# Folding head-attention products on GpSimd and VectorE, and a new order of the small matmuls around the mixing layers

## The chip, the cores and the metric

The kernel runs on 8 cores of one Trainium2 chip, in one launch. Each core has five engines with instruction streams of their own: TensorE (PE, matrix products), VectorE (DVE), ScalarE (ACT), GpSimd (POOL) and SyncE (SP). The streams meet only at semaphores: an engine stops at a wait, and everything behind that wait in its stream waits too. The metric is the device time of one execution in microseconds (us), that of the slowest core.

## The reference

2048 rows of 128 numbers go through four residual layers. `_layernorm` stands ahead of each.

```python
x = x + attn_a(_layernorm(x))     # 16 heads of 8, softmax over all 2048 rows, rotary positions
x = x + ffn(_layernorm(x))
x = x + attn_b(_layernorm(x))
x = x + ffn(_layernorm(x))

# attn_b: attention among the 16 heads of one row
scores = einsum('bshd,bsgd->bshg', q, k) / sqrt(8)
context = einsum('bshg,bsgd->bshd', softmax(scores), v)
out = context @ W_out + b_out

# ffn: each row is mixed with the row before it
xr = mu_r * x + (1 - mu_r) * x_prev
xk = mu_k * x + (1 - mu_k) * x_prev
out = sigmoid(xr @ W_r.T) * (relu(xk @ W_k.T) ** 2 @ W_v.T)
```

## The kernel before

Each core computes 256 rows of the result ("own" rows), held as two tiles of 128 rows, t = 0 and t = 1. Since `ffn` looks one row back, each core also carries one or two rows ahead of its own, the "halo", on one partition (`xh`, `xnh`, `mv[:, QT]`). The first 126 us or so are the projections and `attn_a`; the change does not touch them. What follows is short dependent work on the two tiles: `ffn`, `attn_b`, `ffn`. All order is written out by hand: each engine's block issues its instructions in program order, and `wait_ge` and `then_inc` are the only ties.

**Layer norm and `ffn`.** VectorE adds the projection to `xa` (`project`), takes mean and variance (`moments`: BATCH_NORM_STATS2, then AGGREGATE), ScalarE takes the root (`deviation2`), VectorE normalises (`normal`, to `xn2`). TensorE turns the tile (`turn_own`, a transpose through `ident`), ScalarE copies it to `xT`, and TensorE's `mix(f)` makes keys, gates ("receptance") and values: `keys` of both tiles, `receptance` of both, then the values of both. VectorE squares the keys (`square`), ScalarE takes the tanh of the receptance, and VectorE's `mix(f, t)` joins both into the new `xa`. `keep_warm(n)` issues n matmuls of 512 columns whose result nobody reads; `stay_warm(layer, n, m)` issues n, waits for the variances of both tiles, and issues m. `WARM` holds n and m of each layer. In the first `ffn` the one-column receptance of the halo row stands behind `stay_warm(1, 4, 3)` in TensorE's stream.

**`attn_b`** cannot be a plain matmul, because each row has its own 16x16 score matrix. VectorE forms products q·k for every (d, head, other head) with 0-stride operands: `qk_products(t)` writes 8 slices (d = 0 to 7) of 256 columns to `prod[:, t]`, in two instructions of four slices each (`qk_first`, `qk_second`). TensorE sums the eight slices by multiplying each with the identity into one PSUM bank (`qk_summed`). VectorE subtracts the row's maximum (`below_max`), ScalarE takes exp to `he`. Then `v_first(t)` and `v_rest(t)` write the probability times v for every (other head g, head, d): 16 slices of 128 columns to `prod[:, 2 + t]`, eight by each instruction, and TensorE sums 16 slices with the identity (`hv_summed`). `divide_ctx(t)` divides by the sums of the exps; `head_sums(0)` is made on GpSimd by halving, `head_sums(1)` on VectorE. The halo row goes the same way on 16 partitions, its steps named `t_...`, mostly on GpSimd: `t_query`, `t_scores`, then `t_limit` on VectorE, exp on ScalarE, `t_values` on GpSimd, `t_output` on VectorE.

Tiles share memory, so the profile names them by the buffer that holds them: `prod` reads as `probs`, `he` as `kst`, `q_sb` and `he0` as `kf`, `relu`, `act2`, `gate`, `mixed` and `ctx_t` as `xnT`, `xn2` as `xn`.

Of the kernel before, what the change touches and what calls it, by code (L numbers as in the profile page):

```python
# [20 lines left out]
P = 128  # L21
# [25 lines left out]
WARM = (5, (4, 3), (0, 2), (4, 3))  # L47
WARM_COPY = 2
HALO = 2
# [9 lines left out]
QK_HALF = HD // 2  # L59
HV_HALF = H // 2  # L60
# [99 lines left out]
def build(nc, x_in, xh_in, table_in, w_early_in, w_late_in, cols_in, const_in, dmask_in, ones_in, sel_in, out):  # L160
    with ExitStack() as ctx:
# [3 lines left out]
        def sem(name):  # L165
            return ctx.enter_context(nc.semaphore(name))
# [118 lines left out]
        rows_filled, h_row_copied, h_summed = map(sem, ("rows_filled", "h_row_copied", "h_summed"))  # L285
        sel_loaded = sem("sel_loaded")
# [45 lines left out]
        def bank(n, a=0, b=CHUNK):  # L332
            return psum[:, n, a:b]
# [98 lines left out]
        def _(pool):  # L432
# [156 lines left out]

            t_query()  # L590
            t_scores()
            head_sums(0)
            t_values()
# [230 lines left out]
        def _(dve):  # L824
# [226 lines left out]
            def square(f, t):  # L1051
# [3 lines left out]
                dve.wait_ge(key_ready, QT * f + t + 1)  # L1055
                dve.tensor_scalar(relu[:, a:b], keys, 0.0, None, ALU.max).then_inc(relu_ready, 1)
                dve.wait_ge(relu_ready, QT * f + t + 1)
# [41 lines left out]
            for t in range(QT):  # L1099
                mix(0, t)  # L1100
                moments(2, t)
# [59 lines left out]

            qk_products(0)
# [12 lines left out]
            t_output()  # L1175
# [19 lines left out]
        def _(pe):  # L1195
# [346 lines left out]
            def mix(f):  # L1542
                for t in range(QT):
                    a, b = (t * P + (HALO if t > 0 or f > 0 else 0), HALO + (t + 1) * P)
                    pe.wait_ge(xT_ready, QT * 2 * f + t + 1)
                    to = bank(KEY_BANK[t], 0, b - a)
                    pe.matmul(to, w_mu[:, 2, :], xT[:, 1 + a:1 + b], start=True, stop=False)
                    pe.matmul(to, w_mu[:, 3, :], xT[:, a:b], start=False, stop=True).then_inc(key_ready, 1)
                for t in range(QT):
                    receptance(OWN0 + t * P, P, bank(GATE_BANK[t], 0, P)).then_inc(r_ready, 1)  # L1550
                for t in range(QT):
                    at = HALO + t * P
                    pe.wait_ge(act2_ready, QT * f + t + 1)
                    pe.matmul(bank(VAL_BANK[t], 0, P), act2[:, at:at + P], late(WVAL_T), start=True,
                              stop=True).then_inc(val_ready, 1)
                if f == 0:
                    pe.wait_ge(gate_ready, QT)
                    pe.matmul(psum[0:1, GATE_BANK[1], 0:P], act2[:, HALO - 1:HALO], late(WVAL_T), start=True,
                              stop=True).then_inc(valh_ready, 1)
# [13 lines left out]
            mix(0)  # L1573
# [26 lines left out]
            project_halo()  # L1600
            for t in range(QT):
                for d in range(HD):
                    if d == 0:
                        pe.wait_ge(qk_first, t + 1)
                    if d == QK_HALF:
                        pe.wait_ge(qk_second, t + 1)
                    last = pe.matmul(bank(SCORE_BANK[t], 0, H * H), ident, prod[:, t, d * H * H:(d + 1) * H * H],  # L1607
                                     start=(d == 0), stop=(d == HD - 1))
                last.then_inc(qk_summed, 1)
# [10 lines left out]
            for t in range(QT):  # L1620
                for g in range(H):
                    if g == 0:
                        pe.wait_ge(hv_first, t + 1)
                    if g == HV_HALF:
                        pe.wait_ge(hv_second, t + 1)
                    last = pe.matmul(bank(SUM_BANK[t], 0, P), ident, prod[:, 2 + t, g * P:(g + 1) * P],  # L1626
                                     start=(g == 0), stop=(g == H - 1))
                last.then_inc(hv_summed, 1)
            turn_ctx(0)
# [11 lines left out]
            pe.wait_ge(xTh_ready, 3)  # L1641
            mix(1)
# [112 lines left out]
```

## Time and profile before

| | us |
|---|---|
| device time, median of 3 runs | 174.71 (173.4 to 176.8) |
| the profiled execution's own time | 173.89 |
| span of its slowest core (core 2), first to last instruction | 172.1 |
| spans of the eight cores | 169.3 to 172.1 |
| busy on core 2: TensorE, VectorE, ScalarE, GpSimd | 156.5, 127.4, 117.8, 65.3 |
| share of the chain of waits on core 2: TensorE, ScalarE, VectorE | 78%, 11%, 6% |

The span is 1.8 us shorter than the execution's time; that remainder lies before the first and after the last instruction. The rows below come from the profile's page, which is of core 2, and from the trace of core 0 of the same execution, on which TensorE's granted clock stood at full speed to the end of its work. An fp32 matmul leaves two records, so "x32" of such a form is 16 matmuls.

### The profile page before, as it was taken

How to read it: one execution, taken by the hardware profiler on the slowest of the kernel's cores; microseconds unless marked ns; L12 is line 12 of the kernel's file. 1: busy time of each engine (PE TensorE's matmuls, PEld its weight loads, DVE VectorE, ACT ScalarE, POOL GpSimd, SP SyncE). 2: the span in 40 equal slices, each digit the busy share in tenths (PEclk: the TensorE clock that was granted, in tenths of full speed). 3: DMA queues.
4: the chain of work that ended last, by engine and by line, in shares of the span. 5: the costliest groups of instructions: out<-in, count | busy, mean ns of one | idle time of the engine just before them, and what ended most of it. 6: DMA issues, size and time to landing. Idle time of an engine off the chain costs nothing.

```text
span 172.1 us, 3714 instructions; the slowest of 8 cores (169.3 to 172.1 us)
## 1 busy us (share of the span) xinstructions
PE 156.5 (91%) x1371; PEld 76.7 (45%) x1371; DVE 127.4 (74%) x251; ACT 117.8 (68%) x243; POOL 65.3 (38%) x139
## 2 busy tenths in 40 slices
PE   7999899986999999999999999998989999689882
PEld 2346453432433343343333333323446558589551
DVE  2789789896899979989999989980055875393363
ACT  3496775469998987988989979899575552122251
POOL 8948679580443155345643522010000026312000
PEclk9999999999999999999999999999999969969999
DMA  6980025555444531022201200000000000000001
GB/s 119 211 271 27 0 66 146 73 61 68 68 57 69 69 53 17 6 27 23 24 10 16 27 2 2 4 0 4 0 0 4 0 0 0 0 0 4 0 0 32
DMA packets 5033, 6.70 MB, mean 39 GB/s; under 512 B 1930, under 2 KB 3100, under 8 KB 5012
## 3 DMA queue, kind: packets, MB, share of 16 engines
q1 hardware_dynamic: 3448, 5.09, 13.9%
q0 software_dynamic: 1568, 1.38, 7.6%
q8 instruction: 11, 0.18, 0.5%
q14 instruction: 6, 0.05, 0.1%
HBM read 3.38 MB, written 0.33 MB: 22 GB/s over the span
## 4 chain that ended last, share of the span: by engine, by line
PE 78%; ACT 11%; DVE 6%; issue 4%; DVEq 0%
PE psum L1447 17%; PE psum L1393 11%; PE psum L1430 10%; PE psum L1626 5%; ACT probs L729 5%; PE psum L1200 5%; PE psum L1607 4%; PE psum L1256 2%; PE psum L1504 2%; ACT probs L651 2%; PE psum L1412 2%; PE psum L1282 2%; PE psum L1236 2%; PE psum L1237 1%; DVE mpart L967 1%
## 5 line engine op out<-in xcount | busy, mean ns | idle before, releaser
L967 DVE TENSOR_REDUCE mpart<-psum 128x1 f32<-128x1024 f32 x64 | 76.0, 1219 | 8.8 <-PE psum L1393 8.8
L729 ACT ACTIVATE probs<-psum 128x512 f32<-128x512 f32 x128 | 69.6, 596 | 8.2 <-PE psum L1430 5.6
L1447 PE MATMUL psum<-probs,v 128*32 128x256 f32 x512 | 40.0, 390 | 1.1 <-ACT acc_sb L737 1.1
L1430 PE MATMUL psum<-qmx,kst 50*128 50x256 bf16 x256 | 25.0, 270 | 3.0 <-ACT probs L729 1.8
L1393 PE MATMUL psum<-kst,qst 50*128 50x512 bf16 x128 | 25.0, 386 | 0.3
L379 POOL DMA_DIRECT2D kst<-k_parts x42 | 24.5, 591 | 0.3 <-POOL k_parts L465 0.3
L489 POOL CAST nmax_p<-nmax 128x4 bf16<-128x4 f32 x16 | 3.2, 202 | 50.1 <-DVE nmax L974 50.1
L1393 PEld LDWEIGHTS psum<-kst,qst 50*128 50x128 bf16 x128 | 6.1, 92 | 25.1 <-issue 21.9
L1447 PEld LDWEIGHTS psum<-probs,v 128*32 128x32 f32 x512 | 10.8, 108 | 14.1 <-issue 9.9
L1430 PEld LDWEIGHTS psum<-qmx,kst 50*128 50x128 bf16 x256 | 9.6, 93 | 12.6 <-ACT probs L729 8.2
L1200 PE MATMUL psum<-acc_sb 128*128 128x512 bf16 x30 | 10.0, 460 | 1.5 <-DVE acc_sb L902 1.2
L1626 PE MATMUL psum<-probs,const 128*128 128x128 f32 x64 | 9.0, 313 | 2.1 <-DVE probs L1126 2.1
L600 ACT ACT_TABLE_LOAD x8 | 10.3, 1283 | 0.9 <-PEq L1749 0.7
L1626 PEld LDWEIGHTS psum<-probs,const 128*128 128x128 f32 x64 | 8.9, 227 | 2.5 <-DVE probs L1126 2.5
L982 DVE TENSOR_REDUCE o_sum<-psum 128x36 f32<-128x72 f32 x8 | 1.9, 233 | 9.6 <-PE psum L1456 9.3
L1504 PE MATMUL psum<-kst 114*128 114x512 bf16 x27 | 7.3, 381 | 0.8 <-DVE mv L1038 0.8
L720 ACT CAST qmx<-psum 114x256 bf16<-114x256 f32 x16 | 6.0, 373 | 2.9 <-PE psum L1415 2.0
L533 POOL TENSOR_TENSOR xa<-xa,w_late 128x256 f32<-128x256 f32 x1 | 0.7, 725 | 17.1 <-DVE xnh L1029 17.1
L1607 PE MATMUL psum<-probs,const 128*128 128x256 f32 x32 | 7.2, 382 | 0.0
L1607 PEld LDWEIGHTS psum<-probs,const 128*128 128x128 f32 x32 | 6.0, 190 | 1.7 <-issue 1.0
L444 POOL TENSOR_SCALAR probs<-x,rstd,shift 128x128 f32<-128x128 f32 x11 | 5.0, 470 | 3.1 <-DVE shift L843 3.0
L828 DVE BATCH_NORM_STATS2 stats<-x 128x6 f32<-128x128 f32 x16 | 3.5, 280 | 3.1 <-DMA x<-in_x 3.1
(206 smaller groups left out, 220.0 us busy)
## 6 DMA issues: line engine op xcount, KB each, us to landing
x<-in_x SPq DMA_DIRECT2D x4, 256.0 KB, 5.3
w_late<-in_w_late SPq DMA_DIRECT2D x1, 832.0 KB, 6.5
kst<-k_parts SPq DMA_DIRECT2D x14, 48.0 KB
kst<-k_parts POOLq DMA_DIRECT2D x14, 48.0 KB, 2.7
kst<-k_parts SPq DMA_DIRECT2D x14, 32.0 KB
kst<-k_parts POOLq DMA_DIRECT2D x14, 32.0 KB, 2.7
qst<-q_scratch SPq DMA_DIRECT2D x2, 168.0 KB
qst<-q_scratch SPq DMA_DIRECT2D x2, 112.0 KB
```

What stands on the lines that cost most here:

```text
L379: queue.dma_start(kst[a + first:a + first + n * HD, h, :], k_parts[h * HD:(h + 1) * HD, part, half].rearrange("r n t -> r (n t)").unsqueez ...
L600: act.activation(warm[:, n:n + 1], eps[:], func)
L720: act.copy(qmx[0:ALL_ROWS, h % 2, :], psum[0:ALL_ROWS, n % SLOTS, 0:OWN]).then_inc(ring_taken, 1)
L729: act.activation(probs[:, (h // 2) % 2, h % 2, KT_ITEM * g:KT_ITEM * (g + 1), :].rearrange("p t n -> p (t n)"), bank(n % SLOTS), ACT.Exp, ...
L967: dve.tensor_reduce(mpart[:, h % 2, qt, n:n + 1], max_banks(use), AX_X, ALU.max).then_inc(max_taken, 1)
L1200: pe.matmul(to, warm_rows[:, 0:to.shape[0]], warm_rows[:], start=True, stop=True)
L1393: last = pe.matmul(max_banks(use)[:, half * CHUNK:(half + 1) * CHUNK], qst[a:b, h, qt * P:(qt + 1) * P], kst[a:b, h, n * CHUNK:(n + 1) * C ...
L1430: last = pe.matmul(bank((first + half) % SLOTS)[:, k * OWN:(k + 1) * OWN], kst[a:b, h, t * P:(t + 1) * P], qmx[a:b, h % 2, :], start=True, ...
L1447: last = pe.matmul(acc_strips(pair)[STRIP * s:STRIP * (s + 1), :], v32[:, t, 2 * pair + e, :], probs[:, pair % 2, e, t, :], start=(it == 0 ...
L1504: pe.matmul(bank(7), kst[0:ALL_ROWS, 1, 0:P], kst[0:ALL_ROWS, 1, 0:CHUNK], start=True, stop=True)
L1607: last = pe.matmul(bank(SCORE_BANK[t], 0, H * H), ident, prod[:, t, d * H * H:(d + 1) * H * H], start=(d == 0), stop=(d == HD - 1))
L1626: last = pe.matmul(bank(SUM_BANK[t], 0, P), ident, prod[:, 2 + t, g * P:(g + 1) * P], start=(g == 0), stop=(g == H - 1))
```

## The change

Four things change, all behind `attn_a`.

1. **Scores.** Slices 6 and 7 of `prod[:, t]` are added onto slices 4 and 5 by one elementwise addition of 512 columns (`qk_fold`), on GpSimd for t = 0 and on VectorE for t = 1. TensorE sums 6 slices per tile instead of 8.
2. **Head sums of tile 1.** GpSimd adds slices 6 and 7 onto 4 and 5 (`fold_half`, 256 columns), VectorE adds slices 12 to 15 onto 8 to 11 (`fold_rest`, 512 columns). TensorE sums 10 slices instead of 16. Tile 0 keeps its 16.
3. **Order on VectorE, GpSimd and TensorE in `attn_b`.** VectorE issues `v_first(0)` ahead of `below_max(1)`, `t_limit` ahead of `v_rest(0)`, `t_output` ahead of `head_sums(1)`, and inverts both sums ahead of both divisions; GpSimd does `t_values` ahead of `head_sums(0)`; TensorE does the halo's two small products one place earlier.
4. **Order in both `ffn` layers.** The halo's receptance stands behind one idle matmul instead of seven, without a wait for the variances; `WARM` goes from (4, 3) to (1, 3) and, in the last layer, from (4, 3) to (3, 3). `mix` becomes `keys_of`, `gates_of`, `values_of`, issued as keys 0, keys 1, gates 0, values 0, gates 1, values 1. VectorE finishes both tiles' new `xa` before it takes the moments of either.

The diff, cut to its core:

```diff
-WARM = (5, (4, 3), (0, 2), (4, 3))
+WARM = (5, (1, 3), (0, 2), (3, 3))
-QK_HALF = HD // 2
-HV_HALF = H // 2
+QK_HALF, QK_SLICES = HD // 2, 6
+HV_HALF, HV_QUARTER = H // 2, H // 4
...
+        def qk_fold(t):
+            a, b, c = (n * H * H for n in (QK_HALF, QK_SLICES, HD))
+            return prod[:, t, a:b], prod[:, t, a:b], prod[:, t, b:c]
+        def hv_fold(t, a, b):
+            n = (b - a) // 2 * P
+            return (prod[:, 2 + t, a * P:a * P + n], prod[:, 2 + t, a * P:a * P + n],
+                    prod[:, 2 + t, a * P + n:b * P])
...
 # gpsimd
+            def fold_scores(t):
+                pool.wait_ge(qk_second, t + 1)
+                pool.tensor_tensor(*qk_fold(t), ALU.add).then_inc(qk_folded[t], 1)
+            def fold_half():
+                pool.wait_ge(hv_first, 2)
+                pool.tensor_tensor(*hv_fold(1, HV_QUARTER, HV_HALF), ALU.add).then_inc(hv_half_folded, 1)
+            fold_scores(0)
             t_query()
             t_scores()
+            t_values()
+            fold_half()
             head_sums(0)
-            t_values()
...
 # vector
             for t in range(QT):
                 mix(0, t)
+            for t in range(QT):
                 moments(2, t)
...
-                dve.wait_ge(h_rsum_ready, t + 1)
+                dve.wait_ge(h_rsum_ready, QT)
...
             below_max(0)
+            fold_scores(1)
+            v_first(0)
             below_max(1)
-            v_first(0)
+            t_limit()
             v_rest(0)
             v_first(1)
-            t_limit()
             v_rest(1)
+            fold_rest()
+            t_output()
             head_sums(1)
+            invert_sums(1)
             invert_sums(0)
-            invert_sums(1)
             divide_ctx(0)
-            t_output()
             divide_ctx(1)
...
 # tensor
             turn_halo(1)
-            stay_warm(1, *WARM[1])
+            keep_warm(WARM[1][0])
             pe.wait_ge(w_mu_ready, 4)
             pe.wait_ge(xTh_ready, 1)
             receptance(OWN0 - 1, 1, psum[0:1, 5, 0:P]).then_inc(rh_ready, 1)
+            keep_warm(WARM[1][1])
             turn_own(1)
...
-            mix(0)
+            keys_of(0, 0)
+            keys_of(0, 1)
+            gates_of(0)
+            values_of(0, 0)
+            gates_of(1)
+            values_of(0, 1)
...
+            for t in range(QT):
+                pe.wait_ge(qk_first, t + 1)
+                sum_scores(t, range(QK_HALF))
+                pe.wait_ge(qk_folded[t], 1)
+                sum_scores(t, range(QK_HALF, QK_SLICES)).then_inc(qk_summed, 1)
...
+            pe.wait_ge(hv_first, 2)
+            sum_heads(1, range(HV_QUARTER))
+            pe.wait_ge(hv_half_folded, 1)
+            sum_heads(1, range(HV_QUARTER, HV_QUARTER + 2))
+            pe.wait_ge(hv_rest_folded, 1)
+            sum_heads(1, range(HV_HALF, H - HV_QUARTER), end=True).then_inc(hv_summed, 1)
             pe.wait_ge(t_ctx_ready, 1)
             pe.matmul(bank(5, 0, 1), t_ctx[:], ...).then_inc(t_col_ready, 1)
-            project_ctx(0)
+            turn_ctx(0)
             pe.wait_ge(t_col_copied, 1)
             pe.matmul(psum[0:1, 5, 0:P], t_ctxT[:], late(WOUT), ...).then_inc(t_proj_ready, 1)
+            project_ctx(0)
             turn_ctx(1)
             project_ctx(1)
```

TensorE's stream where the first `ffn` begins, before, and then as changed (kst rows are the idle matmuls; w_mu,xT with one row is the halo's receptance):

```order
L1526 MATMUL psum<-const,xnh 128x2
L1504 MATMUL psum<-kst 128x512 x7
L1539 MATMUL psum<-w_mu,xT 1x128 x2
L1499 MATMUL psum<-const,xn 128x128 x2
L1504 MATMUL psum<-kst 128x512 x2
```

```order
L1561 MATMUL psum<-const,xnh 128x2
L1539 MATMUL psum<-kst 128x512
L1574 MATMUL psum<-w_mu,xT 1x128 x2
L1539 MATMUL psum<-kst 128x512 x3
L1534 MATMUL psum<-const,xn 128x128 x2
L1539 MATMUL psum<-kst 128x512 x2
```

The halo's receptance moved ahead of three idle matmuls, and three idle matmuls are gone.

VectorE's stream in `attn_b`, from the last products of q and k to the divisions, before:

```order
L1113 TENSOR_TENSOR probs<-kf,psum 128x1024
L1118 TENSOR_REDUCE h_nmax<-psum 128x16
L1120 TENSOR_TENSOR kf<-psum,h_nmax 128x256
L1118 TENSOR_REDUCE h_nmax<-psum 128x16
L1120 TENSOR_TENSOR kf<-psum,h_nmax 128x256
L1126 TENSOR_TENSOR probs<-kst,psum 128x1024
L1129 TENSOR_TENSOR probs<-kst,psum 128x1024
L1126 TENSOR_TENSOR probs<-kst,psum 128x1024
L1137 TENSOR_REDUCE t_max<-t_s 16x1
L1139 TENSOR_SCALAR t_bias<-t_max 16x1
L1129 TENSOR_TENSOR probs<-kst,psum 128x1024
L1132 TENSOR_REDUCE h_sum<-kst 128x16
```

And as changed:

```order
L1143 TENSOR_REDUCE h_nmax<-psum 128x16
L1145 TENSOR_TENSOR kf<-psum,h_nmax 128x256
L1189 TENSOR_TENSOR probs<-probs 128x512
L1151 TENSOR_TENSOR probs<-kst,psum 128x1024
L1143 TENSOR_REDUCE h_nmax<-psum 128x16
L1145 TENSOR_TENSOR kf<-psum,h_nmax 128x256
L1162 TENSOR_REDUCE t_max<-t_s 16x1
L1164 TENSOR_SCALAR t_bias<-t_max 16x1
L1154 TENSOR_TENSOR probs<-kst,psum 128x1024
L1151 TENSOR_TENSOR probs<-kst,psum 128x1024
L1154 TENSOR_TENSOR probs<-kst,psum 128x1024
L1193 TENSOR_TENSOR probs<-probs 128x512
```

The first v product of tile 0 moved ahead of the second maximum, and two rows of 512 columns are new, the folds.

GpSimd's stream in `attn_b` from the halo row's scores on (L547, later L560, are halvings, on t_prod for the halo row and on kst for the sums of the exps of tile 0), before:

```order
L547 TENSOR_TENSOR t_s<-t_prod 16x16
L547 TENSOR_TENSOR kst<-kst 128x128
L547 TENSOR_TENSOR kst<-kst 128x16x4
L547 TENSOR_TENSOR kst<-kst 128x16x2
L547 TENSOR_TENSOR h_sum<-kst 128x16
L584 TENSOR_TENSOR t_prod<-t_qkv,t_e 16x128
```

And as changed:

```order
L560 TENSOR_TENSOR t_s<-t_prod 16x16
L597 TENSOR_TENSOR t_prod<-t_qkv,t_e 16x128
L560 TENSOR_TENSOR t_prod<-t_prod 16x8x8
L560 TENSOR_TENSOR t_prod<-t_prod 16x8x4
L560 TENSOR_TENSOR t_prod<-t_prod 16x8x2
L560 TENSOR_TENSOR t_o<-t_prod 16x8
L609 TENSOR_TENSOR probs<-probs 128x256
L560 TENSOR_TENSOR kst<-kst 128x128
L560 TENSOR_TENSOR kst<-kst 128x16x4
L560 TENSOR_TENSOR kst<-kst 128x16x2
L560 TENSOR_TENSOR h_sum<-kst 128x16
```

The fold of 256 columns is new, and the halvings of kst, which stood right behind t_s, now come last. The other fold of GpSimd, 512 columns, stands ahead of `t_query`.
## Rows read from the trace of the kernel before

**Rows 1.** Span and mean granted clock of three cores

```profile
core 0: 169.9 us, clock 1.000
...
core 2: 172.1 us, clock 0.980
...
core 4: 170.9 us, clock 0.990
```

**Rows 2.** The chain that ended last, core 2: start, length, head sums

```profile
151.39 9.04 PE psum L1626 x64
```

**Rows 3.** The same piece of the chain on core 0

```profile
150.88 7.41 PE psum L1626 x64
```

**Rows 4.** Core 2 from 152 to 153 us: stretch, busy by engine, granted clock (PEclk)

```profile
152.00:153.00 1.00, 1.00 (x7) 1.00 (x7) 1.00 (x2) 0.00 (x0) 0.00 (x0) 0.50 0.00 0
```

**Rows 5.** Timeline of core 0, first `ffn`: start, length, engine, line, form

```profile
130.84 0.35 DVE L1048 TENSOR_SCALAR xn<-xa,mv,rstd 128x128 f32<-128x128 f32 x1
131.08 0.60 PE L1539 MATMUL psum<-w_mu,xT 128*1 128x128 f32 x4
...
132.32 0.46 PE L1547 MATMUL psum<-xT,w_mu 128*128 128x130 f32 x2
...
134.72 0.38 PE L1558 MATMUL psum<-w_late,xnT 128*1 128x128 f32 x2
...
137.86 0.35 DVE L1048 TENSOR_SCALAR xn<-xa,mv,rstd 128x128 f32<-128x128 f32 x1
...
138.16 0.43 PE L1499 MATMUL psum<-const,xn 128*128 128x128 f32 x2
```

**Rows 6.** Timeline of core 0, last `ffn`: tile 1 normalised, first keys

```profile
163.29 0.35 DVE L1048 TENSOR_SCALAR xn<-xa,mv,rstd 128x128 f32<-128x128 f32 x1
...
164.29 0.39 PE L1547 MATMUL psum<-xT,w_mu 128*128 128x128 f32 x2
```

**Rows 7.** Timeline of core 0: products of q and k, score sums, maxima

```profile
139.82 1.22 DVE L1112 TENSOR_TENSOR probs<-kf,psum 128x1024 f32<-128x1024 f32 x1 [0.16 <-ACT kf L795]
...
140.96 1.21 DVE L1113 TENSOR_TENSOR probs<-kf,psum 128x1024 f32<-128x1024 f32 x1
...
141.61 7.17 PE L1607 MATMUL psum<-probs,const 128*128 128x256 f32 x32
...
145.37 0.43 DVE L1118 TENSOR_REDUCE h_nmax<-psum 128x16 f32<-128x256 f32 x1 [0.93 <-PE psum L1607]
...
148.82 0.42 DVE L1118 TENSOR_REDUCE h_nmax<-psum 128x16 f32<-128x256 f32 x1 [2.57 <-PE psum L1607]
```

**Rows 8.** Additions by form, busy us and mean ns: GpSimd 512 columns, then 256

```profile
L461 POOL TENSOR_TENSOR probs<-kf,k_parts 128x512 f32<-128x512 f32 x4 | 4.6, 1155 | 1.1 <-ACT k_parts L619 1.1
...
L533 POOL TENSOR_TENSOR xa<-xa,w_late 128x256 f32<-128x256 f32 x1 | 0.7, 725 | 17.1 <-DVE xnh L1029 17.1
```

**Rows 9.** Additions of VectorE by form, 512 columns

```profile
L862 DVE TENSOR_TENSOR kf<-probs,psum 128x512 f32<-128x512 f32 x4 | 2.8, 688 | 0.1
```

**Rows 10.** Line 908 alone: ns min/median/max, first and last start

```profile
L908 DVE TENSOR_SCALAR probs<-x,rstd,shift x3: 340/1028/1223, 5.4 to 6.6; 128x128 f32<-128x128 f32 x3
```

**Rows 11.** Timeline of core 0, the halo row on GpSimd: scores ready; values

```profile
146.07 0.21 POOL L547 TENSOR_TENSOR t_s<-t_prod 16x16 f32<-16x16 f32 x1
...
153.85 0.40 POOL L584 TENSOR_TENSOR t_prod<-t_qkv,t_e 16x128 f32<-16x128 f32 x1 [5.60 <-ACT t_e L804]
...
155.50 0.20 POOL L547 TENSOR_TENSOR t_o<-t_prod 16x8 f32<-16x8 f32 x1
```

**Rows 12.** Timeline of core 0: first v product, last division, halo's and tile 1's new x

```profile
149.62 1.21 DVE L1126 TENSOR_TENSOR probs<-kst,psum 128x1024 f32<-128x1024 f32 x1
...
158.33 0.29 DVE L1158 TENSOR_TENSOR xnT<-psum,h_rsum 128x128 f32<-128x128 f32 x1 [2.26 <-PE psum L1626]
...
160.03 0.28 DVE L1179 TENSOR_TENSOR xh<-psum,xh 1x128 f32<-1x128 f32 x1 [1.41 <-PE psum L1634]
...
161.50 0.27 DVE L1082 TENSOR_TENSOR xa<-psum,xa 128x128 f32<-128x128 f32 x1
```

More of the change, by code:

```diff
@@ L1540, in receptance, with keys_of, gates_of, values_of @@
                 return last
[L1542 to L1559, printed above, removed]
+            def keys_of(f, t):
+                a, b = (t * P + (HALO if t > 0 or f > 0 else 0), HALO + (t + 1) * P)
+                pe.wait_ge(xT_ready, QT * 2 * f + t + 1)
+                if (f, t) == (1, 0):
+                    pe.wait_ge(xTh_ready, 3)
+                to = bank(KEY_BANK[t], 0, b - a)
+                pe.matmul(to, w_mu[:, 2, :], xT[:, 1 + a:1 + b], start=True, stop=False)
+                pe.matmul(to, w_mu[:, 3, :], xT[:, a:b], start=False, stop=True).then_inc(key_ready, 1)
+            def gates_of(t):
+                receptance(OWN0 + t * P, P, bank(GATE_BANK[t], 0, P)).then_inc(r_ready, 1)
+            def values_of(f, t):
+                at = HALO + t * P
+                pe.wait_ge(act2_ready, QT * f + t + 1)
+                pe.matmul(bank(VAL_BANK[t], 0, P), act2[:, at:at + P], late(WVAL_T), start=True,
+                          stop=True).then_inc(val_ready, 1)
             turn_halo(1)
-            stay_warm(1, *WARM[1])
+            keep_warm(WARM[1][0])
             pe.wait_ge(w_mu_ready, 4)
@@ L1571, in qkv_bias @@
                 pe.matmul(to, ones, late(BQKV_ROW, 3)[0:1, at:at + n], start=True, stop=False)
-            mix(0)
+            keys_of(0, 0)
[4 more added lines that the diff above has]
+            values_of(0, 1)
+            pe.wait_ge(gate_ready, QT)
+            pe.matmul(psum[0:1, GATE_BANK[1], 0:P], act2[:, HALO - 1:HALO], late(WVAL_T), start=True,
+                      stop=True).then_inc(valh_ready, 1)
             ones_row = v32[0:1, 0:P // H, :, HD]
@@ L1600, in _, with sum_scores, sum_heads @@
             project_halo()
-            for t in range(QT):
[L1602 to L1609, printed above, removed]
+            def sum_scores(t, slices):
+                for d in slices:
+                    last = pe.matmul(bank(SCORE_BANK[t], 0, H * H), ident, prod[:, t, d * H * H:(d + 1) * H * H],
+                                     start=(d == 0), stop=(d == QK_SLICES - 1))
+                return last
+            def sum_heads(t, slices, end=False):
+                for g in slices:
+                    last = pe.matmul(bank(SUM_BANK[t], 0, P), ident, prod[:, 2 + t, g * P:(g + 1) * P],
+                                     start=(g == 0), stop=(end and g == slices[-1]))
+                return last
+            for t in range(QT):
+                pe.wait_ge(qk_first, t + 1)
+                sum_scores(t, range(QK_HALF))
+                pe.wait_ge(qk_folded[t], 1)
+                sum_scores(t, range(QK_HALF, QK_SLICES)).then_inc(qk_summed, 1)
             def turn_ctx(t):
@@ L1618, in project_ctx @@
                           stop=True).then_inc(proj_ready, 1)
[L1620 to L1629, printed above, removed]
+            pe.wait_ge(hv_first, 1)
+            sum_heads(0, range(HV_HALF))
+            pe.wait_ge(hv_second, 1)
+            sum_heads(0, range(HV_HALF, H), end=True).then_inc(hv_summed, 1)
+            pe.wait_ge(hv_first, 2)
[4 more added lines that the diff above has]
+            sum_heads(1, range(HV_HALF, H - HV_QUARTER), end=True).then_inc(hv_summed, 1)
             pe.wait_ge(t_ctx_ready, 1)
             pe.matmul(bank(5, 0, 1), t_ctx[:], v32[0:H, 0, 0, HD:VW], start=True, stop=True).then_inc(t_col_ready, 1)
-            project_ctx(0)
+            turn_ctx(0)
             pe.wait_ge(t_col_copied, 1)
             pe.matmul(psum[0:1, 5, 0:P], t_ctxT[:], late(WOUT), start=True, stop=True).then_inc(t_proj_ready, 1)
+            project_ctx(0)
             turn_ctx(1)
```

21 lines of the change are left out of this document (17 added, 4 removed).

## The prediction

> **What bounds the kernel now.** I read first the spans of the cores, then the chain of waits, then the timeline of a core whose clock never fell. The spans [rows 1] show what sets the metric: core 0 needs 169.9 us at full clock, cores 4 and 2 need 170.9 and 172.1 with a mean granted clock of 0.99 and 0.98. Core 2's head sums take 9.04 us, core 0's take 7.41 [rows 2, 3], and in that stretch core 2 was granted 0.50, the 1.2 GHz level [rows 4]: 1.63 us lost, after TensorE had stood idle while VectorE made the first v product. The chain is TensorE for 78%. That does not mean that TensorE is at its peak in the part that changes: from 126 us on three engines hand two tiles to each other, and the reader is to see where TensorE works without a break (score sums, 7.17 us for 16 slices; head sums, 7.41 us for 32) [rows 3, 7] and where it waits for VectorE (2.1 us between the end of the score sums at 148.8 and the head sums at 150.88).
>
> All times below are core 0's.
>
> **A. First ffn, to the first keys.** Tile 1 is normalised from 130.84, but TensorE is still in its idle matmuls and starts the halo's receptance at 131.08, the turns behind it; keys start at 132.32 [rows 5], 1.48 after the start of the normalising. In the last ffn nothing stands in the way, and there it takes 164.29 − 163.29 = 1.00 [rows 6]. The change clears the way (one idle matmul, halo, three idle ones, done before 130.8): keys at 131.84, **0.48 earlier**. Bounds 0.3 to 0.5.
>
> **B. First ffn, keys to the turn of the next layer.** From keys to the turn at 138.16 TensorE has no gap to give: 5.84 us of its own work [rows 5], all of which stays. The halo's value product at 134.72 waits for ScalarE's second gate; with values 0 ahead of gates 1 that gate is ready one value matmul later, 7.41/32 = 0.23 [rows 3], of which some 0.1 is there anyway. So 0.48 − 0.13 = **0.35** is left when TensorE turns the next layer's tiles. VectorE must keep up: its normalising of tile 1 starts at 137.86 before [rows 5], and by the new order (both x first, while ScalarE still loads its table) gains more, some 0.65. So the moments' new place costs nothing and earns nothing, as TensorE is later. If VectorE were late instead, up to 0.3 would go.
>
> **C. Score sums.** One slice of 256 columns costs 7.17/16 = 0.45 [rows 7]. Four slices fewer are 1.79. For tile 0 the fold must be back when TensorE has done its first four slices, at 141.61 − 0.35 + 1.79 = 143.05. The second products end at 142.17 − 0.35 = 141.82 [rows 7]; an addition of 512 columns on GpSimd takes 1.16 [rows 8], so 143.0 to 143.1; by doubling the 256-column row it would be 1.45 and 143.3 [rows 8]. I take a stall of 0.15 (the first row has the same width), bounds 0.05 to 0.3. What GpSimd's fold delays is the halo's t_query behind it, by some 0.4: t_s, 146.28 before [rows 11], comes at about 146.7, and nobody asks for it before 147.6. For tile 1 VectorE takes the maximum first: 145.37 − 0.35 − 2 × 0.45 + 0.15 = 144.27, both steps 0.80 (148.82 to 149.62) [rows 7, 12], the fold 0.69 [rows 9], done at 145.8. TensorE, from 144.1, has done four slices at 145.9. It fits by 0.1; a miss of up to 0.5 is a rival below. The second maximum starts at 148.82 − 0.35 − 1.79 + 0.15 = 146.83, **1.99 earlier**.
>
> **D. Head sums.** Now the order counts. v_first(0) no longer stands behind the second maximum: it starts at 144.27 + 0.80 + 0.65 = 145.7 instead of 149.62 [rows 12]. Then, on VectorE: maximum 1 from 146.85, 0.80; t_limit, two tiny operations, 0.25; three products at a spacing of 1.14 [rows 7], to 151.35; fold_rest 0.69 and its wait, to 152.1; t_output, head_sums(1) and two inversions, five short operations at about the 0.29 of a division [rows 12], 1.4 in all, hence the divisions at about 153.5 and 153.8. TensorE: eight slices from 146.9; second products of tile 0 at 149.1; from there 8 + 10 slices at 0.23 = 4.2, to 153.35. Its three waits fit: fold_half starts when v_first(1) is done (150.3) or t_values is done (its exp at about 148.6 plus 1.85 by 153.85 to 155.70 [rows 11], so 150.5), takes 0.73 [rows 8], and is needed at 152.0; fold_rest at 152.1 is needed at 152.4. head_sums(0) ends at about 152.8 on GpSimd; the first inversion to need it is at 153.2. So both engines end together, VectorE a little later: the last division at 153.8 instead of 158.33 [rows 12], **4.5 earlier**, of which 1.99 is C, 1.4 the six slices, and the rest the 2.1 us of waiting, less what VectorE's longer queue costs.
>
> **E. Division to the new x.** The halo's x is added at 160.03, 1.70 after the last division, tile 1's at 161.50 [rows 12]; VectorE goes from one to the other without a gap. With the halo's two matmuls one place earlier, its chain no longer waits for project_ctx(0), and t_col is copied while tile 0 is turned: division 0 ends at 153.8, the turn and the halo's projection follow, 0.7 in all, so the halo's x comes at 154.5 and tile 1's at 156.0, **5.5 earlier**. The bound from below is no gain here, 5.2 to 4.5 if divisions slip.
>
> **F. Last ffn.** Values 0 start one pair of receptances earlier, 2 × 0.23; squares and the tanh allow 0.3 of it. VectorE's last steps follow. One idle matmul fewer is covered by the wait for the halo's x. **0.3**, bounds 0 to 0.4.
>
> Sum: 5.5 + 0.3 = 5.8 us on a core at full clock. Core 4 gives 170.9 − 5.8 = 165.1. Core 2 gives 172.1 − 5.8 − 1.63 = 164.7, if the clock holds in the head sums; its idle time ahead of them is now under 0.5 us in one piece. With core 4 slowest and the 1.8 us outside the span (173.89 − 172.1): 166.9. The profiled execution is 0.8 below the median of the runs shown (174.71); some of that is which core met the low clock, so I put **167.4**.
>
> **A rule of the skill against the folds.** Three VectorE instructions of one form took 340 to 1223 ns [rows 10], while GpSimd was writing its fills: VectorE does wait for GpSimd at times. The Trainium skill, SBUF — State Buffer, "SBUF: two separate sides", says that the two share a port pair under an exclusive lock, taken by a VectorE op with two SBUF inputs against a GpSimd op that reads SBUF, and that the loser blocks for the whole instruction. The products read PSUM for one input, the new folds do not. By that rule the first rival below is what comes.
>
> **Rivals.**
> 1. *VectorE's folds wait for GpSimd, or miss by their own length.* fold_scores(1) runs while GpSimd does t_query and t_scores (pieces of 0.2 to 0.5), fold_rest while it does head_sums(0) or waits. For: [rows 10], and margins of 0.1 and 0.3 in C and D. Against: gaps between GpSimd's pieces. Price 0.4 + 0.5, with the GpSimd fold at its upper bound 0.15: 168.4. Chance 0.2.
> 2. *The low clock comes back.* TensorE loses idle matmuls, 3 in the first ffn, and waits in pieces. One core that gets 1.2 GHz for a stretch like core 2's pays 1.63 [rows 2, 3] more; 169.0. For: two cores of eight had it before. Against: the 2.1 us idle that went ahead of it is gone. Chance 0.17.
> 3. *The folds do not shorten anything*, because VectorE, with two folds more (1.4 us), is the bound of both sums: then the 3.2 us of slices saved go, the reordering stays, 170.6. For: D ends on VectorE. Against: its 2.1 us of waiting before the first v product is larger than both folds. Chance 0.05.
> 4. *Slower than before.* The mechanism is the clock of 2 for the whole tail: less TensorE work from 141 to 166 keeps it at 1.2 GHz. Each stretch costs about 1.6; with four of them the gain is used up, with five it is 168 + 8 = 175 to 176. Against: score and head sums remain solid work of 5 and 6 us. Chance 0.02.
>
> **Chances.** Forecast 0.56, rivals 0.20, 0.17, 0.05, 0.02. About 2% is what a measurement of this kernel can tell from no change; 171.2 is 2% below. Faster by over 2%: 0.94; within: 0.04; slower: 0.02. The range goes from 165.8 (no core at the low clock, bounds of A to F on the good side) to 169.6 (rival 2 included).
>
> **What the new profile would show.** On a full-clock core: keys of the first ffn 1.0 after the start of tile 1's normalising (A); the turns of the next layer bound by TensorE (B); two score sums of 6 slices, with a gap of 0.15 before the fifth (C); v_first(0) ahead of the second maximum and some 4 us earlier; the last division ending on VectorE, not on TensorE (D); the halo's x about 0.7 after the division (E). Wrong it would be if the GpSimd fold took 2 us, if a VectorE fold showed 1.2 instead of 0.69, or if a half-clock stretch lay in the head sums.

## The result, and the profile after

The changed kernel takes **169.44 us** (median of 4 runs, 168.95 to 169.85) against 175.75 (173.4 to 177.23) for the kernel before on the same chip: ratio 0.972, 95% interval 0.9672 to 0.9769. So it is faster by 2.8%. The forecast was 167.4, from 174.71 before, which is a ratio of 0.958, with a range up to 169.6, which is 0.971: the time is 2.0 us above the forecast and just inside the range, the ratio of 0.972 just outside it. Ratios and intervals rest on fast runs alone, since some executions of any kernel here fall into a slower state; medians are of all runs. The profiled execution took 169.03 us. The cores of the changed kernel, span and mean granted clock:

```profile
core 0: 164.1 us, clock 1.000
core 1: 166.8 us, clock 0.980
core 2: 164.6 us, clock 0.990
core 3: 166.8 us, clock 0.980
core 4: 163.9 us, clock 1.000
core 5: 167.2 us, clock 0.969
core 6: 163.8 us, clock 1.000
core 7: 166.2 us, clock 0.990
```

Against [rows 1] core 0 is 5.8 us shorter, the very sum of the forecast, but the slowest core is not where the forecast had it: five cores were granted less than full clock now, three of them 166.8 us or more. There are two questions: is core 0's 5.8 what the steps said, and what happened to cores 1, 3 and 5?

To compare steps, all times are taken from the same event of each core, the start of the last output sum of the attention before (`o_sum`; 126.50 us on core 0 before, 125.87 after). 0.6 of core 0's 5.8 is thus an earlier arrival, which the edits do not touch. From that event on, cores at full clock agree within 0.02 us (after: cores 0, 4 and 6):

| us after the last o_sum | before | after | gain | forecast |
|---|---|---|---|---|
| keys of the first ffn (A) | 5.82 | 5.35 | 0.47 | 0.48 |
| first q-k product (B) | 13.32 | 13.07 | 0.25 | 0.35 |
| first maximum | 18.87 | 17.99 | 0.88 | 1.10 |
| second maximum (C) | 22.32 | 21.03 | 1.29 | 1.99 |
| first v product | 23.12 | 19.73 | 3.39 | 3.9 |
| last division (D) | 31.83 | 27.82 | 4.0 | 4.5 |
| halo's x (E) | 33.54 | 28.71 | 4.8 | 5.5 |
| last new x (F) | 41.10 | 36.01 | 5.1 | 5.8 |

(The first maximum's 1.10 is 145.37 less 144.27 of step C.) So at full clock the change gives 5.1, not 5.8, and all of the missing 0.7 is lost by the second maximum. The timeline of core 0 of the changed kernel, which answers to [rows 5, 7, 11, 12] (start, length, engine, line, form, idle before and its releaser), from the last o_sum to the last new x:

```profile
125.87 0.23 DVE L1005 TENSOR_REDUCE o_sum<-psum 128x36 f32<-128x72 f32 x1 [4.06 <-PE psum L1491]
...
131.22 0.39 PE L1583 MATMUL psum<-xT,w_mu 128*128 128x130 f32 x2
...
133.84 0.38 PE L1615 MATMUL psum<-w_late,xnT 128*1 128x128 f32 x2
...
134.15 2.01 PE L1606 MATMUL psum<-w_late,v 1*128 1x256 f32 x6
...
136.09 0.81 PE L1623 MATMUL psum<-w_late,v 1*128 1x256 f32 x2
...
141.37 1.27 POOL L605 TENSOR_TENSOR probs<-probs 128x512 f32<-128x512 f32 x1 [1.29 <-DVE probs L1138]
...
143.86 0.42 DVE L1143 TENSOR_REDUCE h_nmax<-psum 128x16 f32<-128x256 f32 x1 [0.31 <-PE psum L1646]
...
144.66 1.01 DVE L1189 TENSOR_TENSOR probs<-probs 128x512 f32<-128x512 f32 x1
...
145.20 0.95 POOL L560 TENSOR_TENSOR t_prod<-t_prod 16x64 f32<-16x64 f32 x2
...
145.60 1.21 DVE L1151 TENSOR_TENSOR probs<-kst,psum 128x1024 f32<-128x1024 f32 x1
145.73 1.13 PE L1646 MATMUL psum<-probs,const 128*128 128x256 f32 x4 [0.18 <-DVE probs L1189]
...
146.86 2.05 PE L1652 MATMUL psum<-probs,const 128*128 128x128 f32 x16
146.90 0.42 DVE L1143 TENSOR_REDUCE h_nmax<-psum 128x16 f32<-128x256 f32 x1
...
149.20 4.29 PE L1652 MATMUL psum<-probs,const 128*128 128x128 f32 x36 [0.29 <-DVE probs L1154]
...
151.09 1.67 POOL L560 TENSOR_TENSOR kst<-kst 128x128 f32<-128x128 f32 x3
151.44 0.69 DVE L1193 TENSOR_TENSOR probs<-probs 128x512 f32<-128x512 f32 x1
...
153.48 0.49 DVE L1183 TENSOR_TENSOR xnT<-psum,h_rsum 128x128 f32<-128x128 f32 x2
...
154.57 0.28 DVE L1214 TENSOR_TENSOR xh<-psum,xh 1x128 f32<-1x128 f32 x1 [0.60 <-PE psum L1685]
...
161.87 0.29 DVE L1091 SCALAR_TENSOR_TENSOR xa<-xnT,xa 128x128 f32<-128x128 f32 x1
```

The score fold of VectorE, L1189, takes 1.01 us, not the 0.69 of [rows 9], and TensorE's last four score matmuls wait for it. Beside it GpSimd's two halvings of the halo row take 0.95. The wait of 2.1 us ahead of the head sums is gone: they follow the score sums at once (146.86), with 0.29 of waiting in their middle. The two divisions start at 153.48, when the head sums end (149.20 + 4.29): both engines end together, as forecast.

Now core 5, TensorE's rows of the same stretch, and its granted clock by microsecond (stretch; busy share and count of PE, PEld, DVE, ACT, POOL; clock; DMA):

```profile
134.87 2.01 PE L1606 MATMUL psum<-w_late,v 1*128 1x256 f32 x6
136.81 1.22 PE L1623 MATMUL psum<-w_late,v 1*128 1x256 f32 x2
...
140.07 1.91 PE L1630 MATMUL psum<-w_late,xT 128*128 128x256 f32 x4
141.78 1.06 PE L1633 MATMUL psum<-w_late,xT 128*128 128x128 f32 x4
```

```profile
136.00:137.00 1.00, 1.00 (x4) 0.32 (x3) 0.73 (x4) 0.40 (x3) 0.00 (x0) 1.00 0.00 0
137.00:138.00 1.00, 1.00 (x3) 0.36 (x4) 0.92 (x5) 0.00 (x0) 0.00 (x0) 0.53 0.00 0
...
143.00:144.00 1.00, 0.65 (x3) 0.13 (x2) 1.00 (x2) 0.92 (x2) 0.11 (x1) 0.56 0.00 0
144.00:145.00 1.00, 1.00 (x5) 0.59 (x4) 1.00 (x2) 0.99 (x3) 1.00 (x1) 1.00 0.00 0
```

Core 5 ends 38.35 after its o_sum against 36.00 at full clock: **2.35 us lost**. Cores 1 and 3 lose 2.2 in the same place (136.4 to 143.2), core 7 1.5 and core 2 0.8 in a stretch half as long. Before, the same place held a fall on cores 2 and 4 alone (138.4 to 141.8 and 137.4 to 140.8), besides the one in core 2's head sums [rows 4], which has indeed gone.

### The profile page after: what moved, and what is told of

It reads as the page before. It is cut to its first block, busy times and chain, and to the rows that moved or that the text cites. A ratio compares the mean times of both kernels' runs of the same rounds, so it can differ in the third digit from the quotient of the medians.

```text
span 167.2 us, 3670 instructions; the slowest of 8 cores (163.8 to 167.2 us)
## 1 busy us (share of the span) xinstructions
PE 154.1 (92%) x1347; PEld 73.3 (44%) x1347; DVE 128.5 (77%) x253; ACT 117.8 (70%) x243; POOL 67.9 (41%) x141
## 4 chain that ended last, share of the span: by engine, by line
PE 67%; ACT 10%; DVE 9%; issue 4%; POOL 4%; DMA 4%; SPq 2%; DVEq 0%; POOLq 0%
PE psum L1482 18%; PE psum L1428 11%; PE psum L1465 11%; ACT probs L752 5%; DMA x<-in_x 4%; PE psum L1646 3%; PE psum L1652 3%; PE psum L1539 2%; PE psum L1235 2%; PE psum L1447 2%; PE psum L1291 2%; PE psum L1317 2%; DVE mpart L990 1%; POOL k_parts L478 1%; POOL probs L474 1%
## 5 line engine op out<-in xcount | busy, mean ns | idle before, releaser
L1235 PE MATMUL psum<-acc_sb 128*128 128x512 bf16 x30 | 9.4, 435 | 1.5 <-DVE acc_sb L925 1.2
L1652 PE MATMUL psum<-probs,const 128*128 128x128 f32 x52 | 6.3, 279 | 0.3 <-DVE probs L1154 0.3
L1652 PEld LDWEIGHTS psum<-probs,const 128*128 128x128 f32 x52 | 6.0, 192 | 0.9 <-DVE probs L1154 0.4
L1646 PE MATMUL psum<-probs,const 128*128 128x256 f32 x24 | 5.6, 388 | 0.0
L478 POOL TENSOR_TENSOR k_parts<-probs,k_parts 128x512 bf16<-128x512 f32 x4 | 4.6, 1157 | 1.5 <-ACT k_parts L646 1.5
```

Of the source, the lines that this page charges most:

```text
L478: pool.tensor_tensor(parts_of(2, c), rest[:, c % 2, :], parts_of(1, c), ALU.subtract).then_inc(k_low, 1)
L1235: pe.matmul(to, warm_rows[:, 0:to.shape[0]], warm_rows[:], start=True, stop=True)
```

## The experiments

Each "falls" figure is the number of cores of eight whose mean clock over the run was 0.98 or less, averaged over all runs under 180 us. On the cores looked at, 0.98 is two stretches like these anywhere in the run and 0.99 is one. It is 1.6 to 2.6 for the kernel before (four sets of runs) and 3.5 for the changed one (four runs).

**1 and 2. Each half alone.** Of the changed kernel, the first and the last ffn as before; of the kernel before, only these two as in the changed one:

```diff
-WARM = (5, (1, 3), (0, 2), (3, 3))     # experiment 1; the reverse in experiment 2
+WARM = (5, (4, 3), (0, 2), (4, 3))
...
-            keep_warm(WARM[1][0])
+            stay_warm(1, *WARM[1])
...
-            keys_of(0, 0)
-            ...
-            values_of(0, 1)
+            mix(0)
```

> The changed kernel with part 4 undone: both ffn layers, the idle matmuls and the place of the moments are those of the kernel before; folds and order in attn_b are the new ones. Theory A (the order and the idle matmuls of part 4 bring TensorE to 1.2 GHz from about 136.5 us on): the clocks are like those of the kernel before, at most 2 or 3 cores at 0.98 to 0.99 in a run, none with two low stretches in a row around 137 to 143; against the kernel before it gains 1.3 us (scores) + 2.7 (head sums) + 0.8 (division to new x) = 4.8 us, which is more than the folds gave inside the changed kernel on its slowest cores. Theory B (the low stretches are chance and lie in both kernels alike): as many low cores as in the changed kernel (4 to 6 per run), gain 4 us at most.

> The kernel before with part 4 alone: idle matmuls, halo's receptance, order of the small matmuls and moments in both ffn layers; attn_b as before. Theory A: 4 to 6 cores of a run have low stretches after 136 us, two in a row on some, and the time is the same as before or slower by 0.5 to 2 us, although a core at full clock gains 0.3 + 0.3 = 0.6 us. Theory B: clocks as before, 0.5 us faster.

Measured: folds and new order alone 169.82 us (169.2 to 170.29), ratio 0.9685 (0.961 to 0.976), falls 1.8; ffn part alone 176.03 (173.73 to 177.28) against 176.19 for the kernel before beside it, ratio 1.0091 (1.0009 to 1.0173), falls 3.9 against 1.6. At full clock experiment 1 ends 36.33 after the o_sum, experiment 2 40.92. So the folds with the new order are worth 4.8 of the 5.1; the ffn part is worth 0.3 on top of them and 0.2 alone. By itself it does not make the kernel faster: the medians are the same, and the ratio of 1.009 rests on three runs. More cores fall, which fits theory A; but theory A also wanted no two stretches in a row without the ffn part, and in experiment 1's profiled run core 1 is at the low clock from 137.9 to 144.7, and three more cores have one stretch. The falls do not need the ffn part.

**3. Idle matmuls put back** ahead of the turns of the first ffn:

```diff
-WARM = (5, (1, 3), (0, 2), (3, 3))
+WARM = (5, (1, 6), (0, 2), (3, 3))
```

> The changed kernel with WARM[1] = (1, 6): the three idle matmuls that were removed ahead of the first ffn stand again, behind the halo's receptance. It costs a full-clock core about 3 x 0.22 = 0.65 us less the slack, so 0.5. If the missing idle matmuls bring the low clock (theory A1), most cores are at 0.99 or above and the slowest core gains 1.5 to 2.5 us net. If the order of the small matmuls does (A2), clocks stay as in the changed kernel and it is 0.5 us slower.

Measured: 169.33 (167.99 to 170.03), ratio 0.9639 (0.9548 to 0.973), falls 1.2. It costs 0.17 at full clock (36.18), not the 0.5 expected, and the run is as long as that of the changed kernel. Fewer cores have two stretches, but in its profiled run three cores still show two in a row at 137 and three show one. More idle work does not cure the falls.

**4 and 5. The bias matmuls with full rows.** The one-row operand is replaced by the 128x128 identity against all rows of the bias constant, in the changed kernel (4) and in the one before (5):

```diff
-                pe.matmul(to, ones, late(BQKV_ROW, 3)[0:1, at:at + n], start=True, stop=False)
+                pe.matmul(to, ones, late(BQKV_ROW, 3)[:, at:at + n], start=True, stop=False)
...
-                qkv_bias(bank(QK_BANK[t], 0, 2 * P), ones_row, 0, 2 * P)
+                qkv_bias(bank(QK_BANK[t], 0, 2 * P), ident, 0, 2 * P)
```

> The changed kernel, with the four bias matmuls ahead of attn_b (2.0 us and 0.8 us of the timeline, one row of weights each) made with the 128x128 identity and all 128 rows of the bias tile, same columns and same result. Theory C (what goes ahead of the fall are these one-row matmuls, in which most of the array stands still though the record says busy): the low stretches from 136.5 us on disappear or become rare, and the slowest core falls from 167 to 164.5 us, 2 to 2.7 us faster than the changed kernel. If only idle time counts and not rows, clocks and time stay as in the changed kernel.

> The kernel before with nothing but the bias matmuls made with the identity. If the one-row matmuls are what goes ahead of the low clock at 137 to 144 us (theory C), the stretches there are gone and only those in the head sums, behind 2.1 us of idle TensorE, are left: slowest core 170 to 171.5 us, 0.5 to 1.5 us faster than the kernel before, since it lost less there than the changed kernel did. Then the change at full clock is worth the difference to the changed kernel with the identity (166.7), 5 to 6 us. If theory C is wrong, it equals the kernel before.

Measured: (4) **166.71 us** (166.29 to 167.0), ratio 0.9511 (0.9438 to 0.9583), falls 0; (5) 173.6 (171.99 to 174.73), ratio 0.9984 (0.995 to 1.0018), falls 0.8. Three cores of (4), the slowest among them (the others have 163.5 to 164.5 at 1.000), and the two instructions on its core 0:

```profile
core 0: 164.4 us, clock 0.999
...
core 4: 165.2 us, clock 0.990
core 5: 163.5 us, clock 1.000
...
```

```profile
134.72 1.88 PE L1606 MATMUL psum<-w_late,const 128*128 128x256 f32 x6
...
136.53 0.70 PE L1622 MATMUL psum<-w_late,const 128*128 128x256 f32 x2
```

No core falls at 137 to 144 any more (core 4's 0.990 is at 42 to 46 us, in the attention before). The same columns, with 128 rows of weights instead of one, are even a little shorter, 1.88 and 0.70 against 2.01 and 0.81; of the 2.7 us between the changed kernel and (4), 0.33 comes from the path at full clock (35.67), the rest from the falls. In the profiled run of (5) no core falls at 137, where two did before, and two cores fall behind the 2.1 us of idle ahead of the head sums (151 to 154). The 0.5 to 1.5 us expected of (5) did not come by its ratio. That one-row matmuls go ahead of these falls, and that the falls go when the rows are filled, is shown: none of the 56 cores in the profiled runs of experiments 4 to 9 and 11, whose first q-k products start anywhere from 12.55 to 13.30 after the o_sum, falls there. The edit fills the rows of both operands at once; which of the two matters, and what in the chip counts them so, is open.

**6. GpSimd kept still** in kernel 4 until VectorE's score fold is done:

```diff
             fold_scores(0)
+            pool.wait_ge(qk_folded[1], 1)
             t_query()
```

> The changed kernel with identity bias, and GpSimd holds its t_query back until VectorE's score fold of tile 1 is done. Theory L (VectorE's fold with two SBUF inputs and GpSimd's additions block one another): the fold takes 0.69 us instead of 1.02, and the second maximum comes 0.3 us earlier. Theory S (it is the fold's own length on these addresses): it stays at 1.0. As t_s then comes some 2 us later, t_limit makes VectorE wait and the whole is slower by 1 to 1.8 us in either case; the row decides, not the time.

```profile
144.55 0.68 DVE L1190 TENSOR_TENSOR probs<-probs 128x512 f32<-128x512 f32 x1
...
146.45 0.42 DVE L1144 TENSOR_REDUCE h_nmax<-psum 128x16 f32<-128x256 f32 x1
...
148.62 0.21 POOL L560 TENSOR_TENSOR t_s<-t_prod 16x16 f32<-16x16 f32 x1
...
148.86 0.16 DVE L1163 TENSOR_REDUCE t_max<-t_s 16x1 f32<-16x16 f32 x1 [1.52 <-POOL t_s L560]
```

The fold is back at 0.68 us and the second maximum 0.34 earlier (20.36 against 20.70). The halo's scores are now late, VectorE waits 1.52 for them, the end comes 1.27 later at full clock (36.94), and the run is 169.06 (167.47 to 170.38), ratio 0.9696 (0.9622 to 0.9771). So the 0.34 is GpSimd's presence; this wait is no cure.

**7. Kernel 4 without the ffn part** (the diff of experiment 1 on it):

> The changed kernel with identity bias and part 4 undone (both ffn layers as before). Without the low clock part 4 should be worth what the timeline of core 0 shows: 0.3 at the next layer's turn and 0.3 at the end, so this kernel is 0.5 to 0.7 us slower than the changed one with the identity. If part 4 is worth nothing at full clock, it is the same.

Measured: 167.49 (166.92 to 168.02), ratio 0.9633 (0.9595 to 0.9671), falls 0, 36.29 at full clock. With the clock out of the way the ffn part is worth 0.6 us at full clock and 0.8 in the run.

**8. Both score folds on GpSimd**, the halo's limit one product later on VectorE, in kernel 4:

```diff
             fold_scores(0)
+            fold_scores(1)          # GpSimd
...
-            fold_scores(1)          # VectorE
...
-            t_limit()
             v_rest(0)
+            t_limit()
```

> The changed kernel with identity bias, with both score folds on GpSimd (tile 1's behind tile 0's) and t_limit one product later. Tile 1's fold is then ready at 144.8 on the time axis of core 0, before TensorE asks at 145.2, and VectorE is rid of 1.0 us. If VectorE's queue is what ends the head sums, and its fold is what TensorE waits for, it gains 0.4 to 0.9 us. If the halo row (t_s 1.2 us later on GpSimd) takes the place of the wait, it is the same or up to 0.5 slower.

```profile
143.68 1.27 POOL L605 TENSOR_TENSOR probs<-probs 128x512 f32<-128x512 f32 x1 [0.99 <-DVE probs L1139]
...
151.10 0.72 POOL L609 TENSOR_TENSOR probs<-probs 128x256 f32<-128x256 f32 x1
151.12 1.67 DVE L1194 TENSOR_TENSOR probs<-probs 128x512 f32<-128x512 f32 x1
...
151.88 0.71 PE L1651 MATMUL psum<-probs,const 128*128 128x128 f32 x4 [0.37 <-POOL probs L609]
```

Measured: 167.52 (167.15 to 168.7), ratio 0.9647 (0.9599 to 0.9695). VectorE's last v product comes 0.4 earlier (23.61 against 24.01), but GpSimd, later with the halo row, makes TensorE wait 0.37 for `fold_half`. Its addition now starts just ahead of VectorE's `fold_rest`, which takes 1.67 instead of 0.69: VectorE was 0.4 early and is 0.6 late behind it, and the end comes 0.6 later (36.28). The block has moved from one fold to the other.

**9. No score fold for tile 1**, TensorE sums its eight slices, in kernel 4:

```diff
             below_max(0)
-            fold_scores(1)
             v_first(0)
```

> The identity kernel with VectorE's score fold of tile 1 dropped: TensorE sums all eight slices of tile 1 instead of six; everything else stays. Theory (the fold, blocked to 1.02 us beside GpSimd, eats most of what it saves): two slices cost TensorE 2 x 0.45 = 0.90, the fold's wait of 0.3 for TensorE goes, so the second maximum comes 0.6 later; VectorE starts v_first(0) 1.0 earlier, and its products end some 0.4 earlier or at the same time; GpSimd's halo steps get shorter by their share of the blocking. TensorE ends the head sums 0.0 to 0.6 later, the run is 166.7 to 167.3 us. Rival (the fold pays in full even when it takes 1.02): the last division comes 0.9 later and the run is 167.6 us or more. Third: the fold does not pay at all, VectorE is the bound of the head sums, and the run is 166.0 to 166.4.

```profile
145.02 0.62 POOL L560 TENSOR_TENSOR t_prod<-t_prod 16x64 f32<-16x64 f32 x2
145.12 1.22 DVE L1151 TENSOR_TENSOR probs<-kst,psum 128x1024 f32<-128x1024 f32 x1 [0.55 <-ACT kst L831]
```

Measured: 167.22 (166.86 to 168.35), ratio 0.9534 (0.9465 to 0.9602). The first v product is 0.30 earlier, the second maximum, the last v product and the end 0.41 later (21.11, 24.42, 36.09). The v product that reads PSUM runs at its 1.22 beside GpSimd, whose two halvings are back at 0.62. So the blocked fold of tile 1 is worth 0.41 of the 0.90 that its two slices cost TensorE; neither the full 0.9 nor nothing. The run came out as the first theory had it, 0.5 us longer than kernel 4's.

**10. The old order of values and gates** in both ffns of the changed kernel (bias of one row):

```diff
             gates_of(0)
-            values_of(0, 0)
             gates_of(1)
+            values_of(0, 0)
             values_of(0, 1)
```

> The changed kernel (bias matmuls of one row) with the value matmuls of tile 0 put back behind the gates of tile 1, in the first and in the last ffn. By the steps of the prediction: the last ffn's squares and gates of tile 0 wait for one pair of receptances more, 0.2 to 0.3 us later at the end of the kernel (step F), and the next layer's turns in the first ffn come 0.1 earlier or at the same time (step B). So a core at full clock ends 0.1 to 0.3 us later, and by the time of the slowest core the run is within 0.5 us of the changed kernel, 169.0 to 169.9. Rival (the order is worth nothing, since VectorE or ScalarE sets both ends): the same time on a full-clock core to within 0.05 us.

```profile
131.74 0.39 PE L1583 MATMUL psum<-xT,w_mu 128*128 128x130 f32 x2
...
134.07 0.38 PE L1615 MATMUL psum<-w_late,xnT 128*1 128x128 f32 x2
```

Measured: 168.83 (168.66 to 170.52), ratio 0.9643 (0.9568 to 0.9718), falls 2.6, no difference from the changed kernel that this can tell; but core 0, at full clock, ends at 35.77, 0.23 *earlier*, against both theories. From keys to the halo's value product it takes 2.33 here and 2.62 in the changed kernel: the new order makes ScalarE's second gate, and with it this product, 0.29 later. In the last ffn the new order gains 0.06.

**11. Kernel 4 with the old order in the first ffn alone.**

> The identity kernel with the value matmuls of tile 0 put back behind the gates of tile 1 in the first ffn alone; the last ffn keeps the new order. With one-row bias matmuls that order (in both ffns) brought the first q-k product 0.30 earlier on a core at full clock, and cost 0.05 in the last ffn. Theory (the halo's value product waits for ScalarE's second gate, which the new order delays): the q-k product comes 0.3 earlier here too, at 12.43 us after the last output sum of attn_a instead of 12.73, and the run is 166.4 us. Rival (with the shorter bias matmuls VectorE's new x and moments set the next layer's turn, so TensorE waits there for what the order saved): under 0.1 earlier, 166.6 to 166.8 us.

```profile
135.82 0.70 PE L1622 MATMUL psum<-w_late,const 128*128 128x256 f32 x2
136.36 0.60 PE L1539 MATMUL psum<-kst 114*128 114x512 bf16 x2
136.66 0.35 DVE L1071 TENSOR_SCALAR xn<-xa,mv,rstd 128x128 f32<-128x128 f32 x1
136.79 0.59 PE L1534 MATMUL psum<-const,xn 128*128 128x128 f32 x2
```

Measured: **166.42 us** (six runs, 166.13 to 167.36 but for one of 185.89, which is not in the ratio), ratio 0.9527 (0.9448 to 0.9606). The q-k product comes 0.18 earlier (12.55), between the two expectations: the halo's value product is 0.30 earlier, but TensorE's second turn, ready behind the idle matmuls, now waits for VectorE's second normalising (136.66 to 137.01), and 0.12 is given back. It is the shortest of the kernels here, by 0.2 on the profiled path; against kernel 4 the times of the runs, 166.42 and 166.71, do not prove it.

## Why the prediction came out as it did

**Bounds (the reading of the spans) failed.** The prediction took core 4's 170.9 as it stood, without asking what its 0.99 had cost and where, and sought the low clock only where [rows 4] showed it, behind an idle of 2.1 us. Core 4's loss, and one of core 2's two, lay at 137 to 142, behind bias matmuls that the record calls busy. Core 4's trace of the kernel before has the row

```profile
138.00:139.00 1.00, 1.00 (x4) 0.63 (x3) 0.25 (x2) 0.67 (x3) 0.00 (x0) 0.50 0.00 0
```

and its last new x came 42.70 after the o_sum, 1.60 later than at full clock; core 2's came 44.11 after it, so it lost 3.0 and not the 1.63 subtracted. Nothing in the sum priced that place, and rival 2, which counts two cores at the low clock, did not ask where the second one's stretch was. This is the step that failed: "Core 4 gives 165.1". The sum put the low clock of the changed kernel at nothing more than what core 4 had had; it cost its slowest core 2.35. That core would be at 167.2 − 2.35 = 164.9 at full clock, and with 1.8 outside the span at 166.7. So the fall is the whole miss of the profiled run, 169.03 against 166.9. That 164.9 is so near to 165.1 is luck: core 4 itself, whose 170.9 held 1.60 of low clock, came to 163.9, at full clock. Rival 2 had the right mechanism (one core or more at the low clock for a stretch, 169.0) but the wrong place, a price of 1.63 instead of 2.35, and a chance of 0.17 for what came on three to five cores in every run. Experiments 4 and 7 show the cause: without one-row matmuls, 166.7 and 167.5, and no falls at 137. That the ffn part makes these falls more frequent is what the counts point to (1.6 to 3.9 on the kernel before, 1.8 to 3.5 on the folds, these two from different sets of runs); why, and which of its edits does it, is open. The idle matmuls taken out are one candidate (experiment 3: 1.2), and the old order of values and gates alone does not stop the falls (experiment 10: 2.6).

**A held**: 0.47 for 0.48; keys stand 1.01 behind tile 1's normalising (130.21 to 131.22).

**B was off in its size.** The price of values 0 ahead of gates 1 was taken as 0.13; it is 0.29 (experiment 10), and the prediction's "0.1 is there anyway" was wrong. Some 0.07 of it came back elsewhere in the ffn part, so the gain at the q-k product is 0.25.

**C is the second term that missed, 1.29 for 1.99.** Three parts. 0.10 is B. 0.11 is GpSimd's fold, 1.27 us where [rows 8] gave 1.155 for an addition of the same width, so the first maximum gained 0.88 and not 1.10. The remaining 0.49 lies between the two maxima: 0.34 is VectorE's fold blocked beside GpSimd (experiment 6); the other 0.15 is left over, and no run isolates it: the "fits by 0.1" did not fit even with GpSimd still. That is the mechanism of rival 1 at its first fold. Its second fold was not lengthened in the changed kernel: L1193 took 0.69, and GpSimd's three halvings beside it 1.67. In experiment 8 it was: 1.67, beginning 0.02 behind a GpSimd addition of 0.72. In the changed kernel GpSimd's first halving (0.44 from 151.09) was all but done when the fold began at 151.44; that it ran free hung on this. The halvings of GpSimd, before (start, length):

```profile
145.38 0.62 POOL L547 TENSOR_TENSOR t_prod<-t_prod 16x64 f32<-16x64 f32 x2
...
146.78 1.17 POOL L547 TENSOR_TENSOR kst<-kst 128x128 f32<-128x128 f32 x3 [0.50 <-ACT kst L808]
```

The rule of the Trainium skill, SBUF — State Buffer, "SBUF: two separate sides" (an exclusive lock between a VectorE op with two SBUF inputs and a GpSimd op that reads SBUF, the loser blocked) agrees with the rows as to which instructions are lengthened: 1.01 against 0.68 with GpSimd still, 1.67 against 0.69 in experiment 8, and no lengthening of the v product with one input in PSUM (1.22).

**D and E held in what they named.** After the second maximum the tail up to the last division won back more than forecast, 2.7 against 2.5, perhaps because some slack took up C's loss; the halo's x came 0.8 behind the end of the first division (153.76 to 154.57) instead of 0.7, and of the 1.0 foreseen for E 0.8 came. D starts the v product 0.65 after the maximum's steps where its own fold takes 0.69; the 0.04 changes nothing.

**F**: 0.26 for 0.3 (halo's x to the last new x, 7.56 before, 7.30 after), but not by its reason. The new order of values and gates gives 0.06 (experiment 10); experiment 1, which has neither it nor the fewer idle matmuls, already has 0.20 of it (7.36). What gave that is open.

**Rival 3** (the folds shorten nothing) did not come: the first maximum is 0.6 earlier in experiment 1 than before, and tile 1's fold is worth 0.41 (experiment 9). **Rival 4** did not come: it needed four stretches on one core, and no core of the profiled run had more than two in the part that changes.

## What to carry to other kernels

Read the granted clock of every core over the whole span before choosing the one that sets the end, and ask of each fall what TensorE did before it, not only whether it was busy: here a run of one-row matmuls went ahead of falls that cost 0.8 to 2.35 us a core, and an identity in their place cost nothing. When work moves to an idle engine, price it by an instruction with the same operands and with the same neighbour running: an addition of two SBUF operands on VectorE beside GpSimd took 1.01 or 1.67, not 0.69. Ask also what the moved work stands ahead of and whom it will then run beside: experiment 6 came back as a later halo row, experiment 8 as a later GpSimd addition that blocked VectorE's second fold.

## What the runs showed of the hardware

- Float32 matmuls with one row of weights are no shorter than with 128: three (six records) took 2.01 us against 1.88, one (two records) 0.81 against 0.70.
- A TensorE that the record calls busy is no guard of the clock: behind 2.8 us of these matmuls it fell to 1.2 GHz on five of eight cores; behind the same columns with 128 rows on none.
- VectorE and GpSimd lengthen one another in both directions when VectorE reads two SBUF operands: VectorE's addition of 512 columns took 0.68 us alone, 1.01 and, just behind a GpSimd addition of 256 columns, 1.67 beside GpSimd; GpSimd's two halvings of 16 rows went from 0.62 to 0.95, its three halvings of the exps from 1.17 to 1.67.
- An addition of 512 columns took GpSimd 1.27 us with all operands in one tensor and 1.155 in [rows 8]; why is open.
